# A one-layer vision transformer with hard-routed experts: choice, embedding pieces and setup columns placed elsewhere in a slot table

## The chip, the cores and the metric

The kernel runs on one core of one Trainium2 chip. The metric is the time of one execution on the device, in microseconds (us). Inputs are in device memory before it starts, and the result is there when it ends.

## What is computed

64 images of 3 x 224 x 224 are cut into 196 patches of 768 values each. Each patch is embedded (768 to 192), normalized, and passes through one attention layer whose queries, keys, values, attention weights and outputs are rounded to few levels, and through a layer of 8 experts of which each token uses one. Cut to what matters:

```python
patches = patchify(x)                                   # 64 x 196 x 768
y = einsum('nsi,oi->nso', patches, W) + b
h = layernorm(y) * ln_w + ln_b

q, k, v = split(layernorm(h) @ Wqkv.T)                  # 12 heads of 16
q = fake_quant(q, s_q, -4, 3) * 16 ** -0.5
k = fake_quant(k, s_k, -4, 3)
v = fake_quant(v, s_v, -4, 3)
attn = fake_quant((q @ k.T) / 12, s_attn, 0, 7)         # no softmax
out = fake_quant(attn @ v, s_after, -4, 3)
h = h + out @ Wproj.T + bproj

t = layernorm(h)
p = softmax((t @ enc_w + enc_b) @ sw_w + sw_b)          # 8 experts
e = argmax(p)
h = h + (gelu(t @ w1[e] + b1[e]) @ w2[e] + b2[e]) * max(p)
```

## The kernel before

The 64 x 196 tokens are 98 tiles of 128 tokens, and 16 groups of 4 images (784 tokens each). A group begins with 6 or 7 tiles of its own. The work of a group is spread over three stages: stage one embeds its tiles, normalizes them and makes the first queries, keys and values; stage two makes the rest of them and the attention; stage three projects, chooses the experts and runs them. In each of 18 passes (`i` = 0 to 17) stage one works for group i, stage two for group i - 1 and stage three for group i - 2, so a steady pass has all three.

A pass has 24 slots. For each engine one function, `body(one, two, three)`, is written out by hand: in every slot `s` it asks tables which operations are due and issues them in the order in which the code stands. No scheduler moves anything. So the order of an engine is set by the tables near the head of the file (L150 to L260) and by the order of the statements in the body. What matters here:

- **TensorE** (PE), body L869 to L915. In even slots the score products of a head pair (`qk`, L799, eight per visit); in the slots of `AV` = 8, 14, 20, 26 (26 is slot 2 of the next pass) the 24 head products (L814), which need the values, the weights `prob` and the bank `near_ps`. Embedding writes into that same bank: `embed(tile, j)`, L733 to L746, is six pieces per tile (L744, two passes each) and a bias row (L746), in the slots that end at `EMBED_END_6`. ScalarE evicts it as `y` (L955). The steps of `FIRST_STEPS` and `SECOND_STEPS` make query and key rows (five products L705, evicted by ScalarE at L998 as `rows`) and values (ten products L705, L1003 as `v`). In slot 1 of the second group's share stands the last key-row step, in slot 7 a values step; slot 13 has none. Expert products `up` are L857, `down` L867, the projection L832 and L833, the turned (transposed) normed rows L754 and L755.
- **Order inside a slot on TensorE**: one piece of embedding, then the step, then the projection, then the other pieces (`ahead`, L899). In the slots of `EMBED_LAST` the step comes first and all pieces last.
- **ScalarE** (ACT): relu of the scores (L987), evictions of steps, of `y`, of the heads (`o_a`, `o_b`, L1010 and L1011), of turned rows (`f_hi`, `f_b`). In a slot the eviction of the step stands ahead of that of the embedding. `EVAC1_6` says in which slot a tile's `y` is evicted.
- **VectorE** (DVE): clips `rows`, `v` and heads (L1320, L1324, L1342, L1357 to L1364), makes `prob` (L1309), the residual (L1371), statistics and normed tiles (L1258, L1269, L1284), the low parts `f_lo` and `f_b`, the experts' part `f_c` (L1422), and the **choice** of the expert: eight short operations per half group, L1391 to L1410, in the slots of `CHOOSE`, after the normed tile of the slot before, and ahead of the step's clips. It waits for GpSimd once, for exponentials. `SPREAD` is where TensorE turns the chosen one-hot rows (L842).
- **Setup**, in pass 0: router columns (`router_columns`, L674) are made of rows that a DMA brought, by the helper L658 and L659, 24 passes of products 8 wide, then biases; they stand behind the six pieces of the first tile. Between pieces there are four products of 512 columns (`busy`, L711) which write nothing of use. Then come the small last columns of the first tile, which need VectorE's sums of what came before. `projection_columns` makes the same kind of columns for the projection, on TensorE in slot `PROJ_ROWS` = 5 between tiles 1 and 2, copied by VectorE in the same slot.
- **DMAs**: SyncE (SP) loads `x` seven tiles ahead and stores each tile two slots after its down products. ScalarE's queue brings the weights.

## Time and profile before

| | |
|---|---|
| median of 3 runs | 986.67 us (986.43 to 988.07) |
| the profiled execution, its own time | 986.65 us |
| span of that execution in the trace | 984.9 us |
| mean granted clock of TensorE | 0.976 |
| busy TensorE / VectorE / ScalarE / GpSimd | 91% / 76% / 69% / 56% |
| instructions in the trace | 24406 |

Busy is the share of the span in which an engine worked. The granted clock is the share of TensorE's full clock that the chip let it have. Times in the trace are microseconds from the start of the span. A wait is time in which an engine stood idle in front of an instruction, and its name is what came last of what the instruction waited for. The lines L... are those of the kernel before.

### The profile page before, as it was taken

How to read it: one execution, taken by the hardware profiler on the slowest of the kernel's cores; microseconds unless marked ns; L12 is line 12 of the kernel's file. 1: busy time of each engine (PE TensorE's matmuls, PEld its weight loads, DVE VectorE, ACT ScalarE, POOL GpSimd, SP SyncE). 2: the span in 40 equal slices, each digit the busy share in tenths (PEclk: the TensorE clock that was granted, in tenths of full speed). 3: DMA queues.
4: the chain of work that ended last, by engine and by line, in shares of the span. 5: the costliest groups of instructions: out<-in, count | busy, mean ns of one | idle time of the engine just before them, and what ended most of it. 6: DMA issues, size and time to landing. Idle time of an engine off the chain costs nothing.

```text
span 984.9 us, 24406 instructions
## 1 busy us (share of the span) xinstructions
PE 898.7 (91%) x7959; PEld 768.3 (78%) x7959; DVE 747.8 (76%) x2854; ACT 680.4 (69%) x1420; POOL 549.7 (56%) x989
## 2 busy tenths in 40 slices
PE   8676899999999999999899889999999999999877
PEld 6665688888878888888777778788888888887656
DVE  3556888788888788888767678887887888888663
ACT  0255878777777778777667577777787777777741
POOL 2624466565647475665636547474665657474442
PEclk8898999999999999999999999999999999999989
DMA  8312021121212121121201112120211211000000
GB/s 249 103 33 67 32 69 50 53 66 42 74 34 77 30 74 46 54 69 38 78 27 57 53 38 64 44 77 30 74 46 54 66 41 62 14 13 14 14 13 29
DMA packets 33185, 53.27 MB, mean 54 GB/s; under 512 B 4780, under 2 KB 19804, under 8 KB 33060
## 3 DMA queue, kind: packets, MB, share of 16 engines
q1 hardware_dynamic: 30464, 49.73, 16.7%
q10 hardware_dynamic: 2596, 1.99, 0.8%
q8 instruction: 65, 1.06, 0.4%
q14 instruction: 60, 0.49, 0.2%
HBM read 42.07 MB, written 9.63 MB: 52 GB/s over the span
## 4 chain that ended last, share of the span: by engine, by line
PE 67%; DVE 10%; ACT 6%; issue 6%; POOL 0%; DMA 0%; DVEq 0%; ACTq 0%
PE near_ps L744 16%; PE mixed_ps L867 13%; PE mixed_ps L857 12%; PE mixed_ps L705 10%; PE scores_ps L799 4%; PE turn_ps L754 3%; ACT relu L987 2%; PE near_ps L814 2%; PE turn_ps L755 2%; ACT y L955 2%; PE mixed_ps L832 1%; PE mixed_ps L833 1%; DVE prob L1309 1%; PE mixed_ps L865 1%; PE near_ps L746 1%
## 5 line engine op out<-in xcount | busy, mean ns | idle before, releaser
L987 ACT ACTIVATE relu<-scores_ps,c_prob 98x784 uint16<-98x784 f32 x384 | 349.2, 910 | 138.8 <-PE scores_ps L799 95.1
L744 PE MATMUL near_ps<-we,x_sb 128*128 128x200 f32 x1164 | 259.4, 345 | 3.6 <-ACT y L955 2.6
L1075 POOL TENSOR_TENSOR ve<-mv,const_sb 128x1 f32<-128x1 f32 x294 | 59.6, 203 | 313.1 <-DVE mv L1471 307.8
L744 PEld LDWEIGHTS near_ps<-we,x_sb 128*128 128x128 f32 x1164 | 196.4, 195 | 12.6 <-issue 8.2
L1078 POOL TENSOR_TENSOR rs<-ve,const_sb 128x1 f32<-128x1 f32 x294 | 173.3, 589 | 23.0
L1095 POOL TENSOR_TENSOR expd<-econst,below 128x8 f32<-128x8 f32 x98 | 169.4, 1731 | 4.3 <-DVE below L1401 4.3
L1309 DVE TENSOR_SCALAR prob<-relu 98x784 bf16<-98x784 uint16 x384 | 149.6, 389 | 10.4 <-ACT relu L987 1.4
L867 PE MATMUL mixed_ps<-w_sb,hid 128*128 128x192 f32 x784 | 146.5, 333 | 0.0
L867 PEld LDWEIGHTS mixed_ps<-w_sb,hid 128*128 128x128 f32 x784 | 127.1, 193 | 2.4
L1284 DVE TENSOR_SCALAR xn<-h,mv,rs 128x192 f32<-128x192 f32 (+1 forms) x196 | 80.0, 408 | 25.6 <-POOL rs L1078 25.3
L1022 ACT ACTIVATE hid<-mixed_ps,b_sb 128x384 f32<-128x384 f32 (+1 forms) x128 | 73.2, 587 | 36.3 <-PE mixed_ps L857 35.0
L1100 POOL TENSOR_TENSOR m<-n,lnw 128x200 f32<-128x200 f32 x98 | 62.3, 635 | 34.2 <-ACT n L961 33.2
L754 PE MATMUL turn_ps<-const_sb,xn 128*128 128x128 f32 x196 | 59.8, 305 | 22.5 <-DVE a_b L1292 11.1
L1269 DVE BATCH_NORM_STATS2 st<-h 128x6 f32<-128x192 f32 x196 | 70.1, 358 | 11.7 <-POOL h L1104 7.8
L961 ACT ACTIVATE n<-y,nb,rs 128x200 f32<-128x200 f32 x98 | 53.8, 549 | 25.2 <-DVE nb L1264 25.2
L998 ACT ACTIVATE rows<-mixed_ps,inv_rows 128x392 int16<-128x392 f32 x96 | 56.4, 587 | 20.9 <-PE mixed_ps L705 20.7
L832 PE MATMUL mixed_ps<-wp_a,o_a 128*128 128x200 f32 x196 | 55.6, 309 | 10.3 <-DVE o_b L1364 5.4
L1104 POOL TENSOR_TENSOR h<-m,lnb 128x200 f32<-128x200 f32 x98 | 60.6, 618 | 7.7
L955 ACT ACTIVATE y<-near_ps 128x200 f32<-128x200 f32 x98 | 32.8, 335 | 42.6 <-PE near_ps L746 35.4
L754 PEld LDWEIGHTS turn_ps<-const_sb,xn 128*128 128x128 f32 x196 | 27.9, 143 | 43.1 <-DVE xn L1284 20.2
L1441 DVE SCALAR_TENSOR_TENSOR out_sb<-mixed_ps,pmax,h 128x192 f32<-128x192 f32 x98 | 40.5, 413 | 25.4 <-PE mixed_ps L867 22.4
L857 PE MATMUL mixed_ps<-f_hi,w_hi_a 128*128 128x384 f32 (+1 forms) x128 | 53.1, 415 | 6.3 <-DVE f_c L1422 3.9
(184 smaller groups left out, 2108.1 us busy)
## 6 DMA issues: line engine op xcount, KB each, us to landing
x_sb<-in_x SPq DMA_DIRECT2D x97, 384.0 KB, 3.1
out<-out_sb SPq DMA_DIRECT2D x98, 96.0 KB, 1.6
we<-in_tok_w SPq DMA_DIRECT2D x6, 96.0 KB, 3.9
x_sb<-in_x SPq DMA_DIRECT2D x6, 64.0 KB, 5.7
h<-in_tok_rows ACTq DMA_DIRECT2D x1, 384.0 KB, 5.4
w_sb<-in_w SPq DMA_DIRECT2D x1, 384.0 KB
hid<-in_w_qkv ACTq DMA_DIRECT2D x1, 288.0 KB, 9.7
hid<-in_w_qkv ACTq DMA_DIRECT2D x2, 144.0 KB, 10.1
```

What stands on the lines that cost most here:

```text
L705: last = pe.matmul(dst, lhs, rhs, start=n == 0, stop=n == 4)
L744: pe.matmul(dst, x_sb[:, tile % X_RING, j], we[:, j], start=j == 0, stop=False)
L754: pe.transpose(turn_ps[:, 0:TT], rows[:, 0:128], ident)
L857: last = pe.matmul(dst, w[:, left], a[:, g.parity, cols], start=k == 0, stop=k == 4)
L867: last = pe.matmul(dst, hid[:, m, cols], w2_sb[:, m], start=False, stop=m == FC - 1)
L987: act.activation(relu16[:, u % 2], scores_ps[0:KEYS, 2 * (u % VISIT):2 * (u % VISIT) + 2, 0:2 * SEQ], ACT.Relu, scale=c_prob[0:KEYS, :]).t ...
L1022: act.activation(hid[:, m, cols], bank[:, 0:cols.stop - cols.start], ACT.Gelu, bias=b1_sb[:, m:m + 1]).then_inc(gelu_out, 1)
L1078: pool.tensor_tensor(rs[:, t], ve[:, t], const_sb[0:TT, C_HALFNEG:C_HALFNEG + 1], ALU.pow).then_inc(rs_sem, 1)
L1095: pool.tensor_tensor(expd[:, t], econst[:, t], below[:, t], ALU.pow).then_inc(pool_exp, 1)
L1269: dve.bn_stats(st[:, tile % NT], src[:, tile % H_RING, 0:EMBED]).then_inc(st_sem, 1)
L1284: dve.tensor_scalar(dst[:, tile % ring], src[:, tile % H_RING, 0:width], mv[:, t, 0:1], rs[:, t], ALU.subtract, ALU.mult).then_inc(dst_sem, 1)
L1309: dve.tensor_scalar(prob[:, u % RING], relu16[:, u % 2], 7.0, None, ALU.min).then_inc(prob_out, 1)
```

## The change

Five places in the tables and the code are different.

- `CHOOSE[0]` is 1 instead of 2: VectorE's eight operations for the first half of a group stand a slot earlier, ahead of the clip of the queries.
- A table `EMBED_FIRST` = slots 1, 7, 13: there TensorE issues all pieces of embedding, with the bias row, ahead of the step and not one piece only.
- `EVAC1_6` has 5 instead of 4 for tile 1: ScalarE's eviction of that `y` goes behind the relu, `f_hi` and `f_b` of slot 5.
- `DOWN_6` has 13 instead of 12 for tile 2: its down products stand behind the embedding pieces of slot 13, and with them VectorE's result and SyncE's store go a slot later.
- At the start the router's columns are made in pairs between the pieces 2, 3, 4 and 5 of the first tile, in the place of the `busy` products there, and the biases alone stand behind the last piece. The projection's columns go from slot 5 to slot 10, and their copies on VectorE from slot 5 to slot 11.

```diff
-EVAC1_6 = [1, 4, 7, 10, 13, 16]
+EVAC1_6 = [1, 5, 7, 10, 13, 16]
...
 EMBED_LAST = [k % SLOTS for k in AV] + [BEHIND_AV]
+EMBED_FIRST = [AV[-1] - SLOTS - 1, AV[0] - 1, AV[1] - 1]
...
-CHOOSE = [2, 9]
+CHOOSE = [1, 9]
...
-DOWN_6 = [10, 11, 12, 18, 19, 23]
+DOWN_6 = [10, 11, 13, 18, 19, 23]
...
-        SET_EMBED, SET_PROJ_ROWS, SET_ATTENTION, SET_SCALES, SET_ALL = 33, 35, 42, 48, 71
-        PROJ_ROWS, PREPARE_PROJECTION, PREPARE_EXPERTS = 5, 4, 9
+        SET_EMBED, SET_ATTENTION, SET_PROJ_ROWS, SET_SCALES, SET_ALL = 33, 40, 42, 48, 71
+        PROJ_ROWS, PREPARE_PROJECTION, PREPARE_EXPERTS = 10, 4, 9
...
-            def router_columns():
+            def router_columns(which):
 
                 pe.wait_ge(set_dve, SET_CENTRED)
                 come(pe, 5)
-                for j in range(KC):
+                for j in which:
                     both_rows(product_ps[:, 32 + 8 * j:40 + 8 * j],
                               lambda n: (tok_rows_a, tok_rows_b)[n][:, 128 * j:128 * j + 128], router_x)
+
+            def router_biases():
+
                 both_rows(product_ps[0:24, 80:88],
...
-                if j < KC - 1:
+                if j < 2:
                     busy(BETWEEN)
+                elif j < KC - 1:
+                    router_columns([2 * j - 4, 2 * j - 3])
                 if j == KC - 1:
...
-                    router_columns()
+                    router_biases()
...
-                    ahead = 0 if s in EMBED_LAST else 1
+                    ahead = 0 if s in EMBED_LAST else len(work) if s in EMBED_FIRST else 1
...
-                    if one and is_first(one) and s == PROJ_ROWS:
+                    if one and is_first(one) and s == PROJ_ROWS + 1:
                         set_projection_columns()
```

On TensorE, in slot 1 of a pass and up to the score products of slot 2, this stands before the change (a name in brackets is the signal waited for):

```order
518 L755 MATMUL turn_ps<-const_sb,xn 64x128
519 L744 MATMUL near_ps<-we,x_sb 128x200
520 L705 MATMUL mixed_ps<-a_hi,wq_hi_a 128x392 [waits dve_lo,rows_out]
521 L705 MATMUL mixed_ps<-a_lo,wq_hi_a 128x392
522 L705 MATMUL mixed_ps<-a_hi,wq_lo_a 128x392
523 L705 MATMUL mixed_ps<-a_b,wq_hi_b 128x392
524 L705 MATMUL mixed_ps<-a_b,wq_lo_b 128x392
525 L744 MATMUL near_ps<-we,x_sb 128x200 x2
526 L746 MATMUL near_ps<-rows_t,first 128x200
527 L799 MATMUL scores_ps<-q_a,k_a 98x196 [waits act_relu]
528 L799 MATMUL scores_ps<-q_a,k_a 98x196 x7
529 L814 MATMUL near_ps<-prob,v_pad 32x196 [waits act_y,v_clip,prob_out]
```

And this after it; the lines are those of the changed file, where L709 is the key-row product, L750 and L752 are the embedding and L805 the score products:

```order
512 L761 MATMUL turn_ps<-const_sb,xn 64x128
513 L750 MATMUL near_ps<-we,x_sb 128x200 x3
514 L752 MATMUL near_ps<-rows_t,first 128x200
515 L709 MATMUL mixed_ps<-a_hi,wq_hi_a 128x392 [waits dve_lo,rows_out]
516 L709 MATMUL mixed_ps<-a_lo,wq_hi_a 128x392
517 L709 MATMUL mixed_ps<-a_hi,wq_lo_a 128x392
518 L709 MATMUL mixed_ps<-a_b,wq_hi_b 128x392
519 L709 MATMUL mixed_ps<-a_b,wq_lo_b 128x392
520 L805 MATMUL scores_ps<-q_a,k_a 98x196 [waits act_relu]
521 L805 MATMUL scores_ps<-q_a,k_a 98x196 x7
522 L820 MATMUL near_ps<-prob,v_pad 32x196 [waits act_y,v_clip,prob_out]
523 L820 MATMUL near_ps<-prob,v_pad 32x196 x23
```

The five key-row products moved from the place after the first piece to behind the bias row, right ahead of the score products.

On VectorE, slots 1 and 2 of an early pass, before, from the query clip to the second operation of the choice:

```order
436 L1320 TENSOR_SCALAR q_a<-rows 128x392 [waits qk_made,rows_out]
437 L1284 TENSOR_SCALAR xn<-h,mv,rs 128x200 [waits turned,pool_rs3]
438 L1300 TENSOR_TENSOR f_lo<-turn_ps,f_hi 128x128 [waits act_hi]
439 L1302 TENSOR_TENSOR f_b<-turn_ps,f_b 64x128
440 L1258 BN_STATS st<-y 128x6 [waits act_y]
441 L1309 TENSOR_SCALAR prob<-relu 98x784 [waits act_relu,av_made,dve_st1]
442 L1471 BN_AGGR mv<-st 128x2
443 L1391 TENSOR_TENSOR logit<-xn,br 128x24 [waits dve_xn3]
444 L1396 TENSOR_REDUCE top<-logit 128x3 [waits choose]
```

And after, where L1326 is the query clip and L1397 to L1416 are the choice:

```order
436 L1397 TENSOR_TENSOR logit<-xn,br 128x24 [waits dve_xn3]
437 L1402 TENSOR_REDUCE top<-logit 128x3 [waits choose]
438 L1407 TENSOR_TENSOR below<-logit,top 128x24 [waits pool_exp,choose]
439 L1408 TENSOR_SCALAR score<-below 128x24 [waits choose]
440 L1409 TENSOR_TENSOR score<-score,const_sb 128x24 [waits choose]
441 L1411 TENSOR_REDUCE best<-score 128x3 [waits choose]
442 L1412 TENSOR_TENSOR score<-score,best 128x24 [waits choose]
443 L1416 CAST onehot<-score 128x3x24 [waits spread,choose]
444 L1326 TENSOR_SCALAR q_a<-rows 128x392 [waits qk_made,rows_out,choose]
445 L1290 TENSOR_SCALAR xn<-h,mv,rs 128x200 [waits turned,pool_rs3]
446 L1306 TENSOR_TENSOR f_lo<-turn_ps,f_hi 128x128 [waits act_hi]
```

All eight operations of the choice moved ahead of the query clip, the normed tile and the low parts.

On TensorE at the start, from the `busy` products after piece 1 on, before:

```order
12 L717 MATMUL near_ps<-we,x_sb 128x192 [waits first_in2]
13 L711 MATMUL mixed_ps<-one_t 128x512 x4
14 L717 MATMUL near_ps<-we,x_sb 128x192 [waits first_in3]
15 L711 MATMUL mixed_ps<-one_t 128x512 x4
16 L717 MATMUL near_ps<-we,x_sb 128x192 [waits first_in4]
17 L711 MATMUL mixed_ps<-one_t 128x512 x4
18 L717 MATMUL near_ps<-we,x_sb 128x192 [waits first_in5]
19 L724 MATMUL near_ps<-rows_t,first 128x192 [waits set_dve]
20 L658 MATMUL mixed_ps<-router_x,h 128x8 [waits loaded5,set_dve]
21 L659 MATMUL mixed_ps<-router_x,h 128x8
```

And after, where L721 is a piece, L715 would be `busy`, and L659 and L660 are the columns:

```order
12 L721 MATMUL near_ps<-we,x_sb 128x192 [waits first_in2]
13 L659 MATMUL mixed_ps<-router_x,h 128x8 [waits loaded5,set_dve]
14 L660 MATMUL mixed_ps<-router_x,h 128x8
15 L659 MATMUL mixed_ps<-router_x,h 128x8
16 L660 MATMUL mixed_ps<-router_x,h 128x8
17 L721 MATMUL near_ps<-we,x_sb 128x192 [waits first_in3]
18 L659 MATMUL mixed_ps<-router_x,h 128x8 [waits loaded5,set_dve]
19 L660 MATMUL mixed_ps<-router_x,h 128x8
20 L659 MATMUL mixed_ps<-router_x,h 128x8
21 L660 MATMUL mixed_ps<-router_x,h 128x8
22 L721 MATMUL near_ps<-we,x_sb 128x192 [waits first_in4]
23 L659 MATMUL mixed_ps<-router_x,h 128x8 [waits loaded5,set_dve]
```

The columns moved between the pieces, and each waits for the load of their rows, group 5 of the loads.

## Rows read from the trace of the kernel before

**Rows 1.** The page, part 4: the chain that ended last, share of the span.
```profile
PE 67%; DVE 10%; ACT 6%; issue 6%; POOL 0%; DMA 0%; DVEq 0%; ACTq 0%
```

**Rows 2.** Waits of TensorE: what for, us in total, times, longest us.
```profile
PE scores_ps L799 <- ACT relu L987: 16.4, 33, 1.2
...
PE near_ps L814 <- ACT y L955: 9.5, 43, 0.5
...
PE mixed_ps L832 <- DVE o_b L1364: 5.4, 8, 0.8
```

**Rows 3.** Timeline of TensorE, pass 6: start us, length us, idle before in brackets.
```profile
287.43 0.34 PE L705 MATMUL mixed_ps<-a_b,wq_lo_b 128*128 128x392 f32 x1
...
288.46 0.38 PE L799 MATMUL scores_ps<-q_a,k_a 32*98 32x196 bf16 x8
289.05 0.70 PE L814 MATMUL near_ps<-prob,v_pad 98*32 98x196 bf16 x24 [0.21 <-ACT y L955]
...
292.70 0.36 PE L832 MATMUL mixed_ps<-wp_a,o_a 128*128 128x200 f32 x1 [0.68 <-DVE o_b L1364]
...
297.56 0.42 PE L857 MATMUL mixed_ps<-f_hi,w_hi_a 128*128 128x384 f32 x1
```

**Rows 4.** Timeline of ScalarE, pass 6, slots 1 and 2.
```profile
285.68 0.59 ACT L998 ACTIVATE rows<-mixed_ps,inv_rows 128x392 int16<-128x392 f32 x1 [0.49 <-PE mixed_ps L705]
286.17 0.91 ACT L987 ACTIVATE relu<-scores_ps,c_prob 98x784 uint16<-98x784 f32 x1
...
287.81 0.59 ACT L998 ACTIVATE rows<-mixed_ps,inv_rows 128x392 int16<-128x392 f32 x1 [0.42 <-PE mixed_ps L705]
288.57 0.34 ACT L955 ACTIVATE y<-near_ps 128x200 f32<-128x200 f32 x1 [0.17 <-PE near_ps L746]
```

**Rows 5.** Timeline of ScalarE, pass 6, slots 7 and 8.
```profile
302.11 0.56 ACT L1003 ACTIVATE v<-mixed_ps,rec 98x384 int16<-98x384 f32 x1
302.87 0.34 ACT L955 ACTIVATE y<-near_ps 128x200 f32<-128x200 f32 x1 [0.19 <-PE near_ps L746]
```

**Rows 6.** Timeline of VectorE, pass 6: last of the choice, and `f_c`.
```profile
291.18 0.21 DVE L1410 CAST onehot<-score 128x72 bf16<-128x72 f32 x1
...
296.91 0.55 DVE L1422 TENSOR_SCALAR f_c<-mixed_ps 8x384 fp32r<-8x384 f32 x1
```

**Rows 7.** One window: length, busy PE, PEld, DVE, ACT, POOL; clock; DMA.
```profile
285.70:289.70 4.00, 3.79 (x51) 3.17 (x49) 1.86 (x7) 3.40 (x7) 0.65 (x2) 1.00 0.09 11
```

**Rows 8.** Timeline of TensorE: expert products of passes 9 and 16.
```profile
461.85 0.42 PE L857 MATMUL mixed_ps<-f_hi,w_hi_a 128*128 128x384 f32 x1 [0.42 <-DVE f_c L1422]
...
914.99 0.42 PE L857 MATMUL mixed_ps<-f_hi,w_hi_a 128*128 128x384 f32 x1 [0.83 <-DVE f_c L1422]
```

**Rows 9.** Timeline of TensorE, pass 6, slots 12 to 14.
```profile
313.68 1.49 PE L867 MATMUL mixed_ps<-w_sb,hid 128*128 128x192 f32 x8
...
316.79 0.70 PE L814 MATMUL near_ps<-prob,v_pad 98*32 98x196 bf16 x24 [0.21 <-ACT y L955]
```

**Rows 10.** Timeline of TensorE at the start.
```profile
10.57 1.03 PE L711 MATMUL mixed_ps<-one_t 128*128 128x512 bf16 x4
11.43 0.49 PE L717 MATMUL near_ps<-we,x_sb 128*128 128x192 f32 x2
...
26.46 0.25 PE L746 MATMUL near_ps<-rows_t,first 128*128 128x200 bf16 x1
...
27.73 2.30 PE L744 MATMUL near_ps<-we,x_sb 128*128 128x200 f32 x12
29.87 0.25 PE L746 MATMUL near_ps<-rows_t,first 128*128 128x200 bf16 x1
30.64 2.27 PE L744 MATMUL near_ps<-we,x_sb 128*128 128x200 f32 x12 [0.52 <-ACT y L955]
```

**Rows 11.** DMA issues: tensor, queue, count, size, us to landing.
```profile
h<-in_tok_rows ACTq DMA_DIRECT2D x1, 192.0 KB, 7.0
```

**Rows 12.** One window at the start, columns as in rows 7.
```profile
19.70:22.90 3.20, 2.73 (x13) 2.65 (x13) 1.56 (x9) 0.34 (x1) 0.00 (x0) 0.50 1.08 309
```

## The prediction

> **What bounds the kernel now.** The chain of waits comes first: 67% of it is TensorE, 10% VectorE and 6% ScalarE [rows 1]. So an operation added to TensorE, or a wait of TensorE that appears or goes, counts in full unless a later wait takes it in; work moved on the other engines counts only through a wait of TensorE. The table of TensorE's waits then says which of them are candidates: 16.4 us for the relu eviction in front of score products, 9.5 us in 43 waits for a y eviction in front of the head products (L814), 5.4 us in 8 waits for the clipped heads `o_b` in front of the projection [rows 2]. The timelines of one middle pass (285 to 318 us) show where the change acts; I looked up the same places in the other passes and counted them by type. The sum is made against the profiled execution's own 986.65 us, 0.02 under the median of 986.67, so no correction is needed.
>
> **Embedding ahead of the key rows, slot 1 (14 passes).** Now the key-row products come first: the last is issued at 287.43, and three embedding pieces follow; head products start at 289.05 after 0.21 of waiting for y [rows 3]. On ScalarE the rows eviction starts 0.38 after that last product (287.81), and is out of the way when y comes, at 288.57 [rows 4]. After the change the embedding is complete first. TensorE has the same work up to the score products at 288.46 [rows 3], so the last key-row product (these are issued 0.18 apart, and a change of line costs some 0.08 more) is issued about 0.26 ahead of them, at 288.20. ScalarE's order is unchanged: rows first, then y. So rows starts at 288.20 + 0.38 = 288.58, and y stands behind it: from a rows eviction to the operation after it takes 286.17 - 285.68 = 0.49 [rows 4]. y at 289.07, head products 0.48 after y (289.05 - 288.57), at 289.55 instead of 289.05. No work of TensorE is added; its wait grows from 0.21 to 0.70. 14 x 0.49 = **+6.9 us**. The lower bound is -0.21 each, if the eviction were hidden.
>
> **The same in slot 7 (15 passes).** The value products are ten L705 before three pieces. Now v is evicted at 302.11 and y at 302.87 [rows 5]. With the ten products last, v starts at about 302.87, y follows (the v eviction is 0.56 long against 0.59 for rows, so 0.46 later), at 303.33: +0.46 or 0.47 each, 15 x 0.47 = **+7.0 us**. The third slot named in the table, 13, has no such step in it; nothing changes there. In pass 1 the slot-1 case is the other way: a wait of 0.34 for rows is covered, -0.2.
>
> **Choice moved from slot 2 to slot 1 (9 passes of one type, 5 of another).** The eight operations of the choice follow each other 0.21 apart, the last at 291.18 [rows 6]: 8 x 0.21 = 1.7 us of VectorE between the head products and the clipping of the heads. In nine passes the projection at 292.70 waits 0.68 for those clips [rows 3, 2]. In front of them VectorE stands idle: of the 4.00 us from 285.70 to 289.70 it is busy 1.86, so 2.14 idle take in the 1.7 [rows 7]. What the choice delays there (query clip, normed tile, low parts, y's statistics) is read by TensorE some microseconds later at the earliest. So the 0.68 goes, but the projection is 0.49 late by the slot-1 effect: 292.51 instead of 292.70. The gain is carried on to slot 6. There the score products and the first expert products (297.56) come next. The score products wait there for a relu; that wait goes, both by the earlier scores and because ScalarE's y eviction of tile 1, which stood ahead of this relu, now follows it. `f_c`, made 0.55 long from 296.91 by a chain that starts with the projection's result [rows 6], becomes late: about 0.19 earlier than now, it ends at 297.27, and the expert products start at about 297.37. That is the same -0.19, so it holds. 9 x -0.68 = -6.1. In the five other passes the expert products wait 0.42 for `f_c` already [rows 8]; VectorE sets the time, TensorE's 0.49 from slot 1 is swallowed: 5 x -0.49 = -2.5. Together **-8.6 us**. For y of tile 1 the later place costs nothing else: its readers are VectorE's statistics in slot 6 and the next tile's first piece, which stands behind ten expert products of 0.18 us spacing. If that cover fails, it is one eviction's 0.3 us, in some passes.
>
> **Down product of tile 2 one slot later (13 passes).** In slot 14 head products wait 0.21 for the y of slot 13 [rows 9]. With the down products of a tile (1.49 us long, eight of them [rows 9]) between the embedding's end and the head products, y is evicted behind them: 13 x -0.21 = **-2.7 us**. The store of that tile goes later on its queue; it is 96 KB out of a queue that is mostly idle, and costs nothing.
>
> **Last passes.** In pass 16 the expert products wait 0.83 for `f_c` at 914.99 [rows 8]; the choice is out of that chain, some 1.3 of it gone, and all but what relu and v still hold comes off: **-0.8 us**. In pass 17 the choice follows its input at once, no gain.
>
> **Start.** Four filler products between two pieces run from 10.57 to 11.43, 0.86 [rows 10]. Three such fills go: -2.6. The 24 passes of column products (0.158 each, 3.7 us) move between the pieces and cost the same. They need the second load of `tok_rows`, which takes 7.0 us to land [rows 11] and was issued at about 4.0, so about 0.45 of waiting appears at 10.6: the biases end 2.1 earlier. The projection's columns leave the place between tiles 1 and 2: from L746 at 26.46 to the next tile at 27.73 are 1.27, while without anything between it is 30.64 - 29.87 = 0.77 [rows 10]: -0.5. Moved to slot 10 they stand on TensorE among waits for y of the first pass. All later work of the first pass hangs on the third tile's y eviction, so the sum of -2.6 less 0.1 for the copies on VectorE is carried: **-2.5 us**. Bounds: if the clock rises no earlier than now although the work comes 2.1 earlier, 1.3 of it is lost (-1.2); if the projection's columns and copies hide fully and the half-clock stretch is shorter by 1 us, -3.5.
>
> By the Trainium skill, "TensorE: Matmul & The Clock Gate", section "HAM oscillation — how this bites in real kernels", bursts of matmuls behind waits start again at the low clock. The row of 19.70 to 22.90 agrees: granted clock 0.50, the 1.2 GHz level, behind the narrow column products and a wait for the sums they feed [rows 12]. By that rule the rival on the clock below would be the rule of this start.
>
> **Sum.** -2.5 + 6.9 + 7.0 - 8.6 - 2.7 - 0.2 - 0.8 = -0.9: 986.65 - 0.9 = **985.7 us**.
>
> **Rivals.**
> *Clock in the start (slower side).* The fillers are wide products (128 x 512) that ran at granted clock 1.00; the columns that take their place are 8 wide. At 1.00 they take 0.158 each; from 19.70 to 22.90, at 0.50, 13 narrow ones took 2.73, so 0.21 each [rows 12]. If the clock falls already in the pieces, 24 columns cost 24 x 0.05 = +1.3, the pieces and biases +0.4, and the next tile, 2.30 long at full clock [rows 10], costs up to its own length more: by estimate the whole stretch +2.3. Then +4.0 against the forecast, **989.7 us**, slower than before. It decides where TensorE's granted clock falls below 1.00 before the biases end. For it: the clock did fall right after the column products. Against it: wide pieces now stand between them. Chance 0.12.
> *The delays of slots 1 and 7 are taken in later (faster side).* Score products wait 33 times for a relu, 16.4 us in all [rows 2]. If the slot-7 delay falls into such a wait in slots 19 and 20 of 13 passes, 6.1 of the 7.0 go, while the 2.7 of the down product are lost the same way: -3.4, **982.3 us**. Against it: these relu evictions hang on TensorE's own score products, and shift with it. Chance 0.13.
> *Embedding ahead hides the eviction.* If y stood ahead of rows and v, both places would give -0.21 instead of +0.49: 29 x 0.7 = 20, less what is absorbed there anyway, about **973 us**. ScalarE's order is against it [rows 4]. Chance 0.03.
> *One size is off.* The terms are right but one is off by half of itself (3 us): 0.22, evenly to both sides, so 982.7 or 988.7.
>
> **How the numbers follow.** The forecast has 0.50, the rivals 0.12, 0.13, 0.03 and 0.22. A measurement can tell about 0.2% (2.0 us) from no change: faster is below 984.7, slower above 988.6. Faster: 0.13 + 0.03 + 0.06 of the forecast's own width (983.7 to 987.7) + 0.10 of the mis-sized = 0.32. Slower: 0.12 + 0.08 of the mis-sized = 0.20. Same: 0.48. The range goes from 981.2 (the 982.3 of the rival less 1.1, what the start can give beyond my value) to 990.0 (989.7 and the 0.3 of the eviction of tile 1), and leaves out the 973 case and the ends of the mis-sized ones.
>
> **What would show it.** Right: head products in slot 2 wait about 0.70 and in slot 8 about 0.67 for y, in slot 14 not at all; the wait of the projection for `o_b` is gone in the middle passes; `f_c` ahead of the expert products about 0.4 in all 14; the biases end near 16.9 and the first turn starts near 34.0 instead of 36.5. Wrong: y ahead of rows on ScalarE; a granted clock below 1.00 before 16 us; new waits of TensorE for query or key clips in slots 2 to 4, from VectorE's fuller slot 1, which are worth 0.3 each and would add 4 us over 14 passes.

## The result, and the profile after

The changed kernel takes 981.59 us (median of 6 runs, 977.68 to 984.20), the kernel before 987.23 (6 runs, 986.43 to 988.07). The ratio is 0.994, with a 95% interval of 0.9914 to 0.9965: about 6 us faster, somewhere between 3.5 and 8.5. The forecast was 985.7, within 0.2% of before, with a range of 981.2 to 990.0. The time lies in the range, 0.4 above its low end; "within 0.2%" was given 0.48 and "faster by more" 0.32, and it was the latter. The same kernel timed a second time (`again` below) has a median of 979.37, which is below the range. Two of the twelve runs of `start_only` below, 1409 and 2084 us, were in a slow state and are left out of its median.

The profiled execution of the changed kernel is the fastest of its six: its own time is 977.68 and its span 975.9, 9.0 less than the span of before. Runs of one kernel differ by several us here, so the 9.0 can't be read as the effect, and I say below which part of it belongs to the change.

The page, its span, the granted clock of TensorE in 40 slices and the chain that ended last (to be held against [rows 1]):

```profile
span 975.9 us, 24384 instructions
...
PEclk7997999999999999999999999999999999999989
...
PE 68%; DVE 9%; issue 7%; ACT 6%; POOL 1%; ACTq 0%; DVEq 0%; POOLq 0%
```

The chain is much the same: TensorE 68% instead of 67%, VectorE 9% instead of 10%. Its waits moved, as the table of TensorE's waits shows (what is waited for, us in total, times, longest), against [rows 2]. Here L820 are the head products, L805 the score products, L863 the expert products and L838 the projection:

```profile
PE near_ps L820 <- ACT y L961: 20.2, 30, 0.7
PE scores_ps L805 <- ACT relu L993: 10.6, 21, 1.2
...
PE mixed_ps L863 <- DVE f_c L1428: 7.9, 16, 0.7
...
PE mixed_ps L838 <- DVE o_b L1364: 3.6, 3, 2.1
```

Waits for y doubled from 9.5 to 20.2 us and lost 13 of their 43 places: slots 2 and 8 wait longer, slot 14 no more. The relu waits fell from 16.4 to 10.6. The waits for `o_b` of L1364 in [rows 2] (5.4 us, 8 times) are gone; the line with the same number here is another (the changed file has 6 lines more, L1358 became L1364). Waits for `f_c` became the third: 7.9 us, 16 times.

The same stretch as in [rows 3] and [rows 9], on TensorE (the rows call it pass 6; counted from i = 0 it is i = 5, and 461.85 in [rows 8] is in i = 8):

```profile
282.16 0.34 PE L709 MATMUL mixed_ps<-a_b,wq_lo_b 128*128 128x392 f32 x1
282.43 0.38 PE L805 MATMUL scores_ps<-q_a,k_a 32*98 32x196 bf16 x8
283.50 0.70 PE L820 MATMUL near_ps<-prob,v_pad 98*32 98x196 bf16 x24 [0.69 <-ACT y L961]
...
285.22 1.25 PE L750 MATMUL near_ps<-we,x_sb 128*128 128x200 f32 x6
286.17 0.40 PE L838 MATMUL mixed_ps<-wp_a,o_a 128*128 128x200 f32 x1
...
290.21 0.37 PE L805 MATMUL scores_ps<-q_a,k_a 32*98 32x196 bf16 x8
291.06 0.42 PE L863 MATMUL mixed_ps<-f_hi,w_hi_a 128*128 128x384 f32 x1 [0.48 <-DVE f_c L1428]
...
310.43 0.70 PE L820 MATMUL near_ps<-prob,v_pad 98*32 98x196 bf16 x24
```

And ScalarE and VectorE there, against [rows 4] and [rows 6]:

```profile
282.54 0.59 ACT L1004 ACTIVATE rows<-mixed_ps,inv_rows 128x392 int16<-128x392 f32 x1 [1.21 <-PE mixed_ps L709]
283.03 0.33 ACT L961 ACTIVATE y<-near_ps 128x200 f32<-128x200 f32 x1
```

```profile
281.00 0.21 DVE L1416 CAST onehot<-score 128x72 bf16<-128x72 f32 x1
281.25 0.26 DVE L1326 TENSOR_SCALAR q_a<-rows 128x392 bf16<-128x392 int16 x1
```

The last key-row product is issued 0.27 ahead of the score products (282.16 and 282.43), the rows eviction starts 0.38 after it, y 0.49 after that, and the head products 0.47 after y, behind a wait of 0.69. From score to head products it is now 1.07, before 0.59 [rows 3]: +0.48. The choice ends at 281.00, and the query clip follows at once. The projection starts at 286.17 with no wait in front of it. Expert products wait 0.48 for `f_c`. In slot 14, y is evicted behind the down products, and 310.43 has no wait.

To see where time comes and goes I take the start of every group of score products (twelve per pass, in the even slots) from both traces, and subtract. Slots 0, 2, 4, ... 22 from left to right, us later (+) or earlier (-) than before:

```
after - before        0      2      4      6      8     10     12     14     16     18     20     22
pass i = 2  117.5  -5.26  -5.23  -5.66  -6.18  -5.67  -5.21  -5.20  -5.21  -5.48  -5.49  -5.48  -5.48
pass i = 5  283.9  -6.07  -6.03  -6.49  -7.02  -6.54  -6.07  -6.08  -6.08  -6.35  -6.33  -6.35  -6.35
pass i = 6  339.1  -6.35  -6.32  -5.84  -6.36  -6.31  -5.84  -5.84  -5.84  -6.11  -6.12  -6.11  -6.12
pass i = 16 903.9  -7.15  -7.15  -7.15  -7.51  -7.94  -7.95  -7.95  -7.95  -7.93  -7.93  -7.93  -7.92
```

A pass in which the projection waited for `o_b` before (i = 5; I call it the `o_b` type, i = 2 to 5 and 9 to 13) ends 0.28 earlier than it began. A pass in which the expert products waited for `f_c` before (i = 6; the `f_c` type, i = 6 to 8, 14 and 15) ends about 0.25 later. Fourteen passes from 117 us on together give only some 2 us, and about 1.4 of them is not the tables' work: two stretches at half clock near 493 and 562 us in the trace of before stand against one near 520 us in the changed kernel's. 5.3 us are there already at 117 us, and the last 1.1 come behind the last row.

### The profile page after: what moved, and what is told of

Read it like the earlier page. It is cut to its first block, busy times and chain, and to the rows that moved or that the text cites. A ratio compares the mean times of both kernels' runs of the same rounds, so it can differ in the third digit from the quotient of the medians.

```text
span 975.9 us, 24384 instructions
## 1 busy us (share of the span) xinstructions
PE 888.1 (91%) x7947; PEld 762.8 (78%) x7947; DVE 741.6 (76%) x2854; ACT 672.4 (69%) x1420; POOL 545.7 (56%) x989
## 3 DMA queue, kind: packets, MB, share of 16 engines
q1 hardware_dynamic: 30464, 49.73, 16.9%
## 4 chain that ended last, share of the span: by engine, by line
PE 68%; DVE 9%; issue 7%; ACT 6%; POOL 1%; ACTq 0%; DVEq 0%; POOLq 0%
PE near_ps L750 16%; PE mixed_ps L863 12%; PE mixed_ps L873 12%; PE mixed_ps L709 12%; PE scores_ps L805 4%; PE near_ps L820 3%; PE turn_ps L760 3%; ACT relu L993 2%; DVE k_b L1337 2%; PE turn_ps L761 2%; PE mixed_ps L839 1%; PE mixed_ps L838 1%; PE mixed_ps L871 1%; ACT y L961 1%; DVE h L1377 1%
## 5 line engine op out<-in xcount | busy, mean ns | idle before, releaser
L750 PE MATMUL near_ps<-we,x_sb 128*128 128x200 f32 x1164 | 250.9, 344 | 4.1 <-ACT y L961 3.1
L750 PEld LDWEIGHTS near_ps<-we,x_sb 128*128 128x128 f32 x1164 | 195.0, 194 | 13.5 <-issue 9.2
L1101 POOL TENSOR_TENSOR expd<-econst,below 128x8 f32<-128x8 f32 x98 | 164.1, 1676 | 3.0 <-DVE below L1407 3.0
L1315 DVE TENSOR_SCALAR prob<-relu 98x784 bf16<-98x784 uint16 x384 | 148.1, 386 | 10.6 <-ACT relu L993 1.3
L873 PE MATMUL mixed_ps<-w_sb,hid 128*128 128x192 f32 x784 | 144.5, 330 | 0.0
L820 PE MATMUL near_ps<-prob,v_pad 98*32 98x196 bf16 x1536 | 44.8, 250 | 20.3 <-ACT y L961 20.2
L863 PE MATMUL mixed_ps<-f_hi,w_hi_a 128*128 128x384 f32 (+1 forms) x128 | 52.5, 410 | 10.3 <-DVE f_c L1428 7.9
L838 PE MATMUL mixed_ps<-wp_a,o_a 128*128 128x200 f32 x196 | 55.9, 311 | 4.7 <-DVE o_b L1364 3.6
```

The costliest lines, as they stand in the source:

```text
L750: pe.matmul(dst, x_sb[:, tile % X_RING, j], we[:, j], start=j == 0, stop=False)
L820: return pe.matmul(near_ps[row:row + 32, col:col + SEQ], v_pad[:, 2 * n + c, pair, odd], prob[:, u % RING, pair % 2, c * SEQ:(c + 1) * SEQ ...
L863: last = pe.matmul(dst, w[:, left], a[:, g.parity, cols], start=k == 0, stop=k == 4)
L873: last = pe.matmul(dst, hid[:, m, cols], w2_sb[:, m], start=False, stop=m == FC - 1)
L1101: pool.tensor_tensor(expd[:, t], econst[:, t], below[:, t], ALU.pow).then_inc(pool_exp, 1)
L1315: dve.tensor_scalar(prob[:, u % RING], relu16[:, u % 2], 7.0, None, ALU.min).then_inc(prob_out, 1)
```

## Experiments

Every kernel was timed beside the kernel before on the same chip. There the kernel before was at 986.9 to 988.2 in the median. The table has medians, and the ratio to the kernel before with its interval.

| kernel | us | ratio (95%) |
|---|---|---|
| changed | 981.59 | 0.9940 (0.9914 to 0.9965) |
| changed, once more (`again`) | 979.37 | 0.9921 (0.9895 to 0.9947) |
| changed, no embedding ahead (`no_ahead`) | 969.00 | 0.9804 (0.9777 to 0.9831) |
| changed, choice in slot 2 (`choose_2`) | 994.29 | 1.0053 (1.0034 to 1.0072) |
| changed, y ahead on ScalarE (`y_first`) | 968.62 | 0.9796 (0.9770 to 0.9822) |
| changed, down in slot 12 (`down_12`) | 984.03 | 0.9945 (0.9923 to 0.9967) |
| changed, y of tile 1 in slot 4 (`evac_4`) | 980.55 | 0.9924 (0.9894 to 0.9954) |
| changed, old columns (`old_columns`) | 983.12 | 0.9937 (0.9906 to 0.9968) |
| changed, whole old start (`old_start`) | 980.34 | 0.9931 (0.9908 to 0.9954) |
| before, new start alone (`start_only`) | 985.09 | 0.9977 (0.9959 to 0.9995) |
| before, embedding ahead alone (`ahead_only`) | 994.61 | 1.0083 (1.0050 to 1.0117) |
| before, choice in slot 1 alone (`choice_only`) | 973.52 | 0.9861 (0.9834 to 0.9888) |
| before, the three table entries (`tables3`) | 970.08 | 0.9827 (0.9799 to 0.9854) |

### The embedding ahead

```diff
-EMBED_FIRST = [AV[-1] - SLOTS - 1, AV[0] - 1, AV[1] - 1]
+EMBED_FIRST = []
```

> Changed kernel with EMBED_FIRST empty, so the embedding stands ahead of the key rows and values no more; all else as changed. My theory (y stands behind the rows and v evictions on ScalarE): the head products in slots 2 and 8 wait 0.2 for y again and the changed kernel's +0.48 and +0.47 go. The slot-7 part in 15 passes gives -7.0, the slot-1 part in 9 passes -4.3, and nothing in the 5 passes that wait for f_c: about 970 us against the changed kernel's 981.6, with the projection of slot 3 again without a wait for o_b. Rival (the delays are taken in by later waits): at most 3 us come back, 978 to 982. Rival (embedding ahead is what gained): slower than the changed kernel.

Measured: 969.0 us, 12.6 under the changed kernel's first median. The rival that the delays are taken in, and the one that embedding ahead is a gain, are both out. The second median of the changed kernel (979.37) makes the difference 10.4. Against the changed kernel's trace the score products come 0.47 or 0.48 earlier from slot 4 on, and 0.47 again from slot 10 on, in each of the 14 passes i = 2 to 15. The theory's number came out, but by way of one part that was wrong: the five `f_c` passes gain as much as the others. TensorE in `no_ahead`, its head products in slots 2 and 8:

```profile
286.84 0.38 PE L805 MATMUL scores_ps<-q_a,k_a 32*98 32x196 bf16 x8
287.43 0.70 PE L820 MATMUL near_ps<-prob,v_pad 98*32 98x196 bf16 x24 [0.21 <-ACT y L961]
...
300.19 0.38 PE L805 MATMUL scores_ps<-q_a,k_a 32*98 32x196 bf16 x8
300.78 0.44 PE L820 MATMUL near_ps<-prob,v_pad 98*32 98x196 bf16 x12 [0.21 <-ACT y L961]
```

The other way round, the kernel before with nothing but the embedding ahead:

```diff
+EMBED_FIRST = [AV[-1] - SLOTS - 1, AV[0] - 1, AV[1] - 1]
...
-                    ahead = 0 if s in EMBED_LAST else 1
+                    ahead = 0 if s in EMBED_LAST else len(work) if s in EMBED_FIRST else 1
```

> The kernel before with the embedding ahead in slots 1, 7 and 13, and nothing else of the change. Theory (y waits behind the rows and v evictions, and VectorE's statistics of that y stand ahead of the choice, so the clips of the heads are as late as the head products): +0.48 in 14 passes and +0.47 in 15, +13.7, so some 1001 us against 987.7. Rival (in the passes where the projection waits for o_b, up to 0.98 of slack takes in slot 1's 0.48): 9 x 0.48 less, +9.4, 997 us. The changed kernel with the choice in slot 2 lay 0.6 per pass above before, with the down product's -0.28 in it, which speaks for the theory.

Measured: 994.61, ratio 1.0083. Its trace grows by +0.47 from slot 4 and +0.47 from slot 10 in every one of the 14 passes, 0.95 per pass, which is the theory's 13 us; the median shows 7. Its six runs lie at 992.8 to 994.9, with a mean granted clock of 0.983, and at 1000.4 and 1002.3, with 0.976 and 0.973. The eleven runs of the kernel before beside it had 0.971 to 0.977, and those at 0.976 took 986.0 to 987.4. So at an equal granted clock the difference is about the 13 of the trace, and the median is low because four runs had a higher clock; more on that at the end of the next section. Why slot 1's part isn't taken in by the wait for `o_b` is in VectorE's timeline of that kernel; TensorE's two lines stand behind it:

```profile
292.31 0.36 DVE L1259 BATCH_NORM_STATS2 st<-y 128x6 f32<-128x192 f32 x1 [1.45 <-ACT y L956]
...
294.55 0.21 DVE L1411 CAST onehot<-score 128x72 bf16<-128x72 f32 x1
...
295.83 0.18 DVE L1365 TENSOR_SCALAR o_b<-o_b 128x64 fp32r<-128x64 int16 x1
```

```profile
292.42 0.70 PE L815 MATMUL near_ps<-prob,v_pad 98*32 98x196 bf16 x24 [0.69 <-ACT y L956]
...
296.07 0.36 PE L833 MATMUL mixed_ps<-wp_a,o_a 128*128 128x200 f32 x1 [0.68 <-DVE o_b L1365]
```

Statistics of the late y stand on VectorE ahead of `prob` and of the eight operations of the choice. With y 0.48 late, the choice (294.55) and the clips of the heads (295.83) are late too, and the wait of 0.68 for `o_b` is still there. The slack that a wait seems to offer isn't there when the engine waited for is late by the same cause.

### y ahead of rows and v on ScalarE

```diff
+                    for tile in first_at(EVAC1, one, s) if s in (1, 7) else []:
+                        embed_evac(tile)
                     if two and s in SECOND_STEPS:
                         step_evac(two, SECOND_STEPS[s])
-                    for tile in first_at(EVAC1, one, s):
+                    for tile in first_at(EVAC1, one, s) if s not in (1, 7) else []:
                         embed_evac(tile)
```

> Changed kernel, but ScalarE evicts y ahead of the rows in slot 1 and ahead of the values in slot 7. Theory: this is what the embedding ahead needs. The head products in slots 2 and 8 then wait for y not at all: y at some 0.3 after the bias row, while the key rows' products (0.9) or the values' (1.0) and the score products still run. -0.69 in slot 2 of the passes that don't wait for f_c (9), less of it in the 5 others, -0.67 in slot 8 of 15 passes, together -16 to -19: 963 to 966 us. Rival (the relu or the clips behind the later rows and v evictions become late): under half of that, 973 or more.

Measured: 968.62, 13.0 under the changed kernel and the same as `no_ahead`. This shows the mechanism: with the embedding ahead and ScalarE's order turned to match, the 13 us are back. It also shows that the embedding ahead, served first, gains nothing more in the steady passes: against `no_ahead` each of them is 0.06 to 0.11 longer. The size was wrong (963 to 966 expected). In its timeline of TensorE:

```profile
282.30 0.38 PE L805 MATMUL scores_ps<-q_a,k_a 32*98 32x196 bf16 x8
282.61 0.70 PE L820 MATMUL near_ps<-prob,v_pad 98*32 98x196 bf16 x24
...
284.67 1.25 PE L750 MATMUL near_ps<-we,x_sb 128*128 128x200 f32 x6 [0.26 <-ACT o_b L1017]
```

The head products follow the score products at once, 0.31 behind. But the next tile's embedding now waits 0.26 for the eviction of the heads, since both use `near_ps`, and that eviction stands behind a relu and the rows. Behind slot 8 the next embedding starts 0.32 after the last turn, where it is 0.11 in `no_ahead`. So -0.42 and -0.46 per place stay of the -0.69 and -0.67.

### The choice

```diff
-CHOOSE = [1, 9]
+CHOOSE = [2, 9]
```

> Changed kernel with CHOOSE[0] back at 2; all else as changed. Theory: the projection of slot 3 waits for o_b again. In the trace the changed kernel's projection comes 0.98 earlier against its head products than before (a wait of 0.68 in the table, and some 0.3 of the product's modelled tail), so 9 passes lose 0.98 each, and the 5 others about 0.5 because f_c gets later with the head products: +9 to +12, about 991 to 994 us. Rival (a wait is worth what the table says): 9 x 0.68 = +6, 988 us. Rival (the choice is off the path): 981 to 982 us.

Measured: 994.29 us, 12.7 above the changed kernel. Its trace against that of the changed kernel: +0.90 to +1.02 from slot 4 on in eight passes, +0.41 to +0.46 in the five `f_c` passes, 0.24 in the pass with a seven-tile group (i = 9), and +1.78 in pass 16; from pass 2 on 11.6 us in all. Of pass 16's 1.78 about 1.0 is clock: the trace of `choose_2` has a stretch at half clock there, while in the changed kernel the same slots run at 1.00. One window of `choose_2`, columns as in [rows 7]:

```profile
919.10:925.10 6.00, 5.10 (x35) 4.62 (x36) 4.19 (x14) 3.04 (x8) 3.91 (x5) 0.72 0.00 1
```

`choice_only` and `tables3` against before, with no such stretch in any of the three traces, have 0.8 in pass 16, so the choice is worth 10.7 us from pass 2 on. In pass i = 9 most of the 0.66 that the projection waited for `o_b` is lost to another wait: in the changed kernel it waits 0.33 there, for the rows. The rival that a wait is worth what its row says (988) is out. TensorE in `choose_2`, slots 2 to 6 of pass i = 5:

```profile
288.91 0.70 PE L820 MATMUL near_ps<-prob,v_pad 98*32 98x196 bf16 x24 [0.69 <-ACT y L961]
...
290.63 1.25 PE L750 MATMUL near_ps<-we,x_sb 128*128 128x200 f32 x6
292.56 0.36 PE L838 MATMUL mixed_ps<-wp_a,o_a 128*128 128x200 f32 x1 [0.68 <-DVE o_b L1370]
...
297.43 0.41 PE L863 MATMUL mixed_ps<-f_hi,w_hi_a 128*128 128x384 f32 x1 [0.44 <-DVE f_c L1428]
```

From the embedding pieces to the projection it is 292.56 - 290.63 = 1.93, and in the changed kernel 286.17 - 285.22 = 0.95. The wait that went has 0.68 in its bracket, the step is 0.98: an idle time is counted from the modelled end of the product before it, and that product's length lies 0.3 past the moment at which the next could be issued.

The converse, on the kernel before:

```diff
-CHOOSE = [2, 9]
+CHOOSE = [1, 9]
```

> The kernel before with CHOOSE[0] = 1 alone. Theory: the projection of slot 3 comes 0.93 earlier in 9 passes, the f_c chain gives 0.42 in the five others, and pass 16 some 1.8: 9 x 0.93 + 5 x 0.42 + 1.8 = 12.3 less, 975.5 us against 987.7. Rival (without the later eviction of y of tile 1 the relu ahead of slot 6 becomes late and takes back up to 0.5 a pass): 975.5 + 4 to 7 = 980 to 982 us.

Measured: 973.52, ratio 0.9861: 13.7 us by the ratio, 11 to 16 by its interval; 12.3 was expected. The steps in its trace are -0.90 to -1.02 and -0.42 to -0.50 again, and -0.8 in pass 16, where 1.8 had been expected. The rival (relu takes it back) is out. This one number in a table is worth more than the whole change.

### Down products in slot 12, y of tile 1 in slot 4

```diff
-DOWN_6 = [10, 11, 13, 18, 19, 23]
+DOWN_6 = [10, 11, 12, 18, 19, 23]
```

> Changed kernel with DOWN_6 of tile 2 back at slot 12; all else as changed. Theory: head products in slot 14 wait for y again and start some 0.28 later against the score products in front of them, in 13 passes: +3.6, about 3.6 above the changed kernel. Rival (worth what the table of waits says, 0.21 each): +2.7. Rival (a later wait takes it in, as in the rival on slots 19 and 20): 0.

Measured: 984.03, and in the trace +0.28 from slot 16 on (+0.27 to +0.31) in each of the 13 passes, 3.6 us; nothing takes it in later. The table's 0.21 is too small by the same tail as above.

```diff
-EVAC1_6 = [1, 5, 7, 10, 13, 16]
+EVAC1_6 = [1, 4, 7, 10, 13, 16]
```

> Changed kernel with EVAC1_6 of tile 1 back at slot 4; all else as changed. Theory: the relu of slot 5 is 0.2 later again and the score products of slot 6 with it, but the expert products behind them wait 0.48 for f_c in every steady pass of the changed kernel and take that in: no change, within 1 us. Rival (y ahead of the relu counts in full): 0.2 to 0.34 in 14 passes, +3 to +5.

Measured: 980.55, not to be told from the changed kernel. The trace has +0.52 at slot 6 in each of the passes i = 2 to 15 and nothing at slot 8, apart from a stretch at half clock that only the other trace has in i = 9. TensorE there:

```profile
293.85 0.38 PE L805 MATMUL scores_ps<-q_a,k_a 32*98 32x196 bf16 x8 [0.45 <-ACT relu L993]
294.19 0.42 PE L863 MATMUL mixed_ps<-f_hi,w_hi_a 128*128 128x384 f32 x1
```

The score products wait 0.45 for the relu, and the expert products 0.34 behind them don't wait; in the changed kernel the first wait is gone and the second is 0.48. So this part of the change is worth nothing: the later bound, `f_c`, comes out at the same time either way.

### The three entries without the rest

```diff
-EVAC1_6 = [1, 4, 7, 10, 13, 16]
+EVAC1_6 = [1, 5, 7, 10, 13, 16]
...
-CHOOSE = [2, 9]
+CHOOSE = [1, 9]
...
-DOWN_6 = [10, 11, 12, 18, 19, 23]
+DOWN_6 = [10, 11, 13, 18, 19, 23]
```

> The kernel before with the three table entries (choice in slot 1, y of tile 1 in slot 5, down of tile 2 in slot 13), without the embedding ahead and without the new start. If the terms add: 987.7 - 12.3 - 3.6 = 971.8 us, and the same kernel with the new start (969.0 in the median) is 1 to 3 below it. If the new start is worth nothing: 969 us.

Measured: 970.08, ratio 0.9827. The terms add: 987.4 less 12 to 14 for the choice and 3.6 for the down products is 970 to 972, and the same kernel with the new start is 1.1 lower in the median. `tables3` holds every part of the change that pays in the steady passes and none that costs.

### The start

```diff
-                if j < 2:
+                if j < KC - 1:
                     busy(BETWEEN)
-                elif j < KC - 1:
-                    router_columns([2 * j - 4, 2 * j - 3])
...
+                    router_columns(range(KC))
                     router_biases()
```

> Changed kernel with the router's columns again behind the last piece and four fillers in every gap; the projection's columns stay in slot 10. Theory: the clock is the cause that the changed kernel's runs differ by 6.5 us (977.7 to 984.2) while before they differ by 1.6. With the fillers back the runs agree within 2 us, the granted clock is 1.00 until the biases end near 18.9, and the first turn starts near 36.0 (0.5 before that of the kernel before). In the median it is within 1.5 us of the changed kernel: the gain of the columns between pieces in time is given back by the clock. Rival (columns between pieces save 2.1 us as predicted): 2 us slower than the changed kernel.

Measured: 983.12, but with runs from 977.27 to 987.75. The expectation that fillers make the runs agree is wrong, and its median tells neither the gain of 2 us nor its absence. In `old_start` the projection's columns and their copies go back to slot 5 as well:

```diff
-        PROJ_ROWS, PREPARE_PROJECTION, PREPARE_EXPERTS = 10, 4, 9
+        PROJ_ROWS, PREPARE_PROJECTION, PREPARE_EXPERTS = 5, 4, 9
...
-                    if one and is_first(one) and s == PROJ_ROWS + 1:
+                    if one and is_first(one) and s == PROJ_ROWS:
```

> Changed kernel with the whole old start: columns behind the last piece, fillers in every gap, the projection's columns in slot 5. If the new start is worth the -2.5 of the prediction, this is 2.5 above the changed kernel. Theory after two traces (the new start loses in the half-clock stretches what it saves in instructions; with the columns alone put back the median was within the runs' spread of the changed kernel): 0 to +1.5, with runs that differ by 4 us or more, as the stretches at half clock before 120 us are others in every run.

Measured: 980.34 (978.79 to 984.11), 1.2 under the changed kernel's first median and 1.0 over its second; the medians tell nothing apart. The granted clock explains part of it: the eight runs of `old_start` had 0.977 to 0.983 and the fourteen of the changed kernel 0.972 to 0.981. At 0.981 the old start has one run, 980.9, and the new one four, 976.8 to 977.8. So the new start seems to save some 3 us at an equal clock and to lose as much by a lower one. And the new start alone, which is the changed kernel with the other four parts undone:

```diff
-EVAC1_6 = [1, 5, 7, 10, 13, 16]
+EVAC1_6 = [1, 4, 7, 10, 13, 16]
...
-EMBED_FIRST = [AV[-1] - SLOTS - 1, AV[0] - 1, AV[1] - 1]
+EMBED_FIRST = []
...
-CHOOSE = [1, 9]
+CHOOSE = [2, 9]
...
-DOWN_6 = [10, 11, 13, 18, 19, 23]
+DOWN_6 = [10, 11, 12, 18, 19, 23]
```

> The kernel before with the new start alone: columns between pieces, the projection's columns in slot 10, and none of the changes to the steady passes. Prediction: -2.5. Theory after two traces: 0 to -1.5 against the kernel before; its steady passes are the same as before to 0.05 us each, so all of the difference lies before 120 us and goes with the granted clock there.

Measured: 985.09, ratio 0.9977: 2.3 us by the ratio, between 0.5 and 4, where 0 to 1.5 was expected and 2.5 predicted. The steady passes of its trace stand still (-1.1 at i = 2, -1.0 at i = 8), so what there is lies in the first 120 us, apart from 2.9 between 440 and 570 us, where the trace of before has two stretches at half clock and this one none. Windows of that start, and TensorE (the biases' last product, and the first turn):

```profile
10.00:14.20 4.20, 4.20 (x28) 3.72 (x25) 2.71 (x9) 0.00 (x0) 0.00 (x0) 1.00 0.87 289
14.20:17.00 2.80, 2.80 (x20) 2.41 (x18) 0.00 (x0) 1.49 (x2) 0.00 (x0) 0.86 0.83 307
17.00:20.00 3.00, 2.24 (x12) 2.15 (x11) 2.13 (x12) 0.00 (x0) 0.00 (x0) 0.50 1.06 330
```

```profile
16.63 0.59 PE L660 MATMUL mixed_ps<-router,h 64*128 64x8 f32 x2
...
21.25 4.34 PE L750 MATMUL near_ps<-we,x_sb 128*128 128x200 f32 x12 [0.52 <-ACT y L961]
...
35.06 0.30 PE L760 MATMUL turn_ps<-const_sb,xn 128*128 128x128 f32 x1 [0.64 <-DVE xn L1290]
```

In the first window TensorE is busy throughout: the wait of 0.45 for the rows' load that I had put in isn't there. (Of the eight traces with the new start five have none, and three wait 0.2, 1.1 and 2.2 for it.) The granted clock is 0.86 in the second, which takes its place, so the biases end at 17.2 (16.9 forecast). The whole of tile 1 then runs at 1.2 GHz: 4.34 for its twelve passes, against 3.67 in the trace of before. The first turn is at 35.06, 1.41 before the 36.47 of before, where 2.5 were forecast. From the trace of before:

```profile
22.95 3.67 PE L744 MATMUL near_ps<-we,x_sb 128*128 128x200 f32 x12 [0.52 <-ACT y L955]
...
36.47 0.45 PE L754 MATMUL turn_ps<-const_sb,xn 128*128 128x128 f32 x1 [1.71 <-DVE xn L1284]
```

The changed kernel's own start, first two windows and then TensorE:

```profile
10.00:14.20 4.20, 4.20 (x24) 3.41 (x22) 2.87 (x10) 0.41 (x1) 0.00 (x0) 1.00 0.99 315
14.20:20.00 5.80, 5.32 (x22) 4.58 (x21) 0.32 (x2) 1.08 (x2) 0.00 (x0) 0.50 0.99 322
```

```profile
14.21 1.01 PE L721 MATMUL near_ps<-we,x_sb 128*128 128x192 f32 x2
...
18.92 0.59 PE L660 MATMUL mixed_ps<-router,h 64*128 64x8 f32 x2
...
37.22 0.30 PE L760 MATMUL turn_ps<-const_sb,xn 128*128 128x128 f32 x1 [0.64 <-DVE xn L1290]
```

From 14.21 a piece takes 1.01, where it took 0.49 before [rows 10], and the biases end at 19.5. There the first turn starts at 37.22, 0.75 later than before. Up to that point the rival on the clock came true, at 3.2 us over the forecast. The prediction put this rival beside waits; here the clock fell at 14.2 without one, as TensorE had been busy for all of the 4.20 us before. The fall itself is in every trace with the new start: from 10 to 19 us the granted clock is 1.00 in the six whose router columns stand behind the last piece, and 0.56 to 0.93 in the eight with the new start.

It was then more than made up. From the first turn to the first score products of pass i = 2 (the third pass), before and changed:

```profile
36.47:117.52 81.05, 58.93 (x445) 48.36 (x445) 55.08 (x206) 45.06 (x101) 35.53 (x78) 0.88 0.17 50
37.22:112.26 75.04, 53.85 (x446) 43.84 (x447) 54.86 (x207) 44.73 (x101) 35.66 (x78) 0.93 0.18 54
```

The last run has no edit: it is the changed kernel once more.

> The changed kernel once more, unaltered, for a second trace of the same code. Theory: from 120 us on its score products lie at the same distances as in the first trace (to 0.1 us per pass), with a step of up to 2 us between 440 and 530 us where a stretch at half clock falls or not; the first score products of pass 1 are 2 to 5 us later than in the first trace, because the stretches at half clock before 120 us fall elsewhere. Median 980 to 984 us. Rival (the first trace's start was typical, -5 us by the second pass): within 1 us of the first trace at 120 us, and a median below 979.

Measured: 979.37 (976.81 to 984.54), and a trace that lies within 0.13 us of the first one until 550 us, its start with the same stretches at half clock. So my theory of a start that is different every time fell, and the rival's was right that far; its median below 979 was missed by 0.4. How many patterns of the start there are, two traces can't tell. Of the other variants of the changed kernel `old_columns` was 0.5 us later at pass 2 and six were 2.5 to 7.3 later, with other patterns. At 556 us it then takes a step of 1.5 that the first trace hasn't. The window from 556 to 561 us, in the first trace and in this one:

```profile
556.00:561.00 5.00, 4.44 (x54) 3.76 (x54) 4.46 (x16) 3.23 (x9) 2.65 (x7) 1.00 0.06 20
556.00:561.00 5.00, 4.58 (x46) 3.75 (x47) 3.75 (x11) 1.69 (x5) 1.78 (x5) 0.66 0.01 3
```

## Why the prediction was right, and where it missed

The time came into the range, and the steady passes behave as described in most steps. But the forecast of 985.7 itself is outside the interval of the ratio, and the second median is below the range, so that the first one is inside it is in part luck. By its steps, in us; "measured" is from steps in the traces for the steady passes, without what the clock does there.

| term | forecast | measured | from |
|---|---|---|---|
| embedding ahead, slot 1 | +6.9 | +6.7 (14 x 0.48) | `no_ahead`, `ahead_only` |
| embedding ahead, slot 7 | +7.0 | +6.6 (14 x 0.47) | the same |
| choice, with pass 16 | -9.4 | -10.7 | `choose_2`, `choice_only` |
| down products in slot 13 | -2.7 | -3.6 | `down_12` |
| start | -2.5 | -2.3 (-0.5 to -4) | `start_only` |
| pass 1 | -0.2 | not measured by itself | |
| sum | -0.9 | -3.3, without pass 1 | |
| whole | | -5.9 (-3.5 to -8.5) | the ratio |

**The embedding ahead** was right in place, cause and size: the wait of 0.69 for y in slot 2, 0.68 in slot 8, ScalarE's order as the reason, and the slower sign. `y_first` shows the cause directly. The values were counted in 15 passes, and the traces show 14.

**The choice** is the term that was mis-sized, by 1.3 us. For eight of the nine `o_b` passes I priced the wait at what its row says, 0.68; the projection moved by 0.98, of which 0.93 stayed. In the ninth (i = 9) another wait took most of it, and 0.24 was left. Pass 16 gave the 0.8 that was forecast. One step was wrong in kind though not in sum: I let the five `f_c` passes swallow slot 1's 0.49. They don't (0.48 there too); instead the choice itself gives 0.42 to 0.46 in them. The reason is probably the one seen in `ahead_only`, that the late y delays VectorE's chain too, but that is not shown for an `f_c` pass. Two errors of about the same size cancelled, by luck.

**The down products** went the way forecast, again with a price from the bracket of a wait: 0.21 for what was 0.28. Both misses have one cause, and it makes 8 x 0.25 + 13 x 0.07 = 2.9 us. That is as much as the whole 2.8 between forecast (+1.8) and measured (-1.0) in the steady passes; the smaller misses cancel.

**The eviction of y of tile 1** I gave as a help in removing the relu wait of slot 6. It does remove it, and it gains nothing.

**The start** was half right. The instructions that go save what was said (biases at 17.2); in this trace the loads didn't hold it up, the clock did. That tile 1 then runs entirely at half clock was within the lower bound, -1.2, and not in the value.

**The rivals.** The clock below 1.00 before the biases end happened in all eight traces with the new start. A granted clock below 1.00 before 16 us, in the changed kernel from 14.2, was a sign that I had named for being wrong. Its price up to the first turn was 3.2 of the 4.0 worked out for it, and still the sign was faster: a start is one of several stretches below full clock, and I had priced only the first. The rival of delays taken in later gave 982.3, nearest to the result, but only by luck, for its reason isn't there: `no_ahead` and `down_12` show that slot 7's delay and slot 14's gain both go through in full. The third, embedding ahead hiding the eviction, was rightly held against ScalarE's order; `y_first` is that case, and it gives 968.6 where 973 was said.

**The first passes** are a term that I had put at -0.2 and that the traces show to be larger. From the first turn to pass i = 2 the five traces without the embedding ahead take 81.0 to 81.8 us, at a granted clock of 0.83 to 0.88; the nine with it take 75.0 to 79.5, at 0.87 to 0.95. `no_ahead` (first line) and `ahead_only` (second line) are one of each:

```profile
37.81:119.57 81.76, 60.82 (x445) 50.38 (x446) 55.48 (x208) 45.29 (x101) 35.81 (x78) 0.83 0.15 49
39.78:117.48 77.70, 54.98 (x446) 45.00 (x447) 54.54 (x205) 44.73 (x101) 35.73 (x78) 0.91 0.17 52
```

So the embedding ahead costs 13 us in the steady passes and gives 1.5 to 6.8 back before them, in these traces. That fits its medians, which show 7 (`ahead_only`) and 10 to 13 (`no_ahead`). It goes with the granted clock; why this order keeps the clock higher there, no run shows.

**What stays open:** 2.6 us between the sum of terms (-3.3) and the ratio's middle (-5.9). The first passes are the likely place, and the intervals of the ratio and of the start cover it, but no kernel here holds the clock fixed, so that the terms of the start and of the first passes can't be told apart to better than some us. Time and clock move together within one kernel: the fourteen runs of the changed one go from 984.5 at a mean granted clock of 0.972 to 976.8 at 0.981. At 0.976 it has three runs, 980.0 to 981.3, and the kernel before twelve beside the variants, 984.7 to 988.0.

## What to carry to other kernels

Work moved ahead on one engine can cost time if the next engine still serves it last: here embedding was put ahead of the key rows on TensorE, but ScalarE still evicted the rows first, and the whole change lost two thirds of its gain to that (969 against 981.6). Served first, it was no gain in the steady passes either (968.6), as another wait for the same bank came in. Price a wait from start to start between two instructions with and without it, not from the idle time in its row, which here was short by the tail of the matmul before (0.98 for 0.68, 0.28 for 0.21). And before reading a step between two traces as the change, look at the granted clock of both there: a step of 1.0 in pass 16 was only that. And before letting a wait absorb a delay, ask whether the engine waited for is itself behind the delayed work.

## What the runs showed of the hardware that I had not expected

The same code gave times that differ by 8 us (976.8 to 984.5), and in `ahead_only` by 9.5, and the two traces of the changed kernel have the same steady passes. What differs between traces are stretches of granted clock 0.50 before 120 us, and later short ones: between 480 and 570 us a trace has none, one or two of these, worth about 1.5 us each. The two traces of the changed kernel agree in their start to 0.1 us; other kernels had other starts. A change of a few narrow products in the first 20 us can therefore come with a change of the time that is larger than they last, in either direction, and a single pair of traces can't tell what it is worth. With products 8 columns wide between the pieces, the clock fell to 0.50 at 14.2 us although TensorE was busy for 5.32 of the next 5.80 us.

The Trainium skill, "TensorE: Matmul & The Clock Gate", section "What's actually happening", says of the slow matmuls at a kernel's start that their number is "run-variable". The mean granted clock of the changed kernel's fourteen runs, 0.972 to 0.981, agrees; its two traces, equal to 0.1 us over the first 500 us, show that it need not be another one every time.
